# Last stage of a two-layer convolution kernel: both octets of a step share one phase of second products

## The diff under test

A step now runs: rests of the first octet, mains of the first, mains of the second, rests of the second, then the second products of both. The sums of the second octet are opened by its mains and closed by its rests, and so become ready four at a time. Model j of the first octet and model j^1 of the second use the same bank, fixed; each main of the second octet waits for the eviction of the bank. VectorE and ScalarE have their other work of a step placed anew, and both stores of a step are issued at the start of the next.

```diff
-        def hid(octet, i):
-
-            return banks[(octet + i) % BANKS][:, 0:COLS]
-
-        def acc(octet):
-
-            return banks[(octet + 1) % BANKS]
+        def hid(o, j):
+
+            return banks[(j % 2 == o) * 4 + j // 2][:, 0:COLS]
+
+        def acc(o):
+
+            return banks[o]
...
+        def wait_group(engine, step, pos):
+
+            engine.wait_ge(first_done, step * WPP + (pos + 1 if pos < OCT else pos // 4 * 4 + 4))
...
+                if step >= 1:
+                    store(step - 1, 0)
+                    store(step - 1, 1)
...
+                evict(step, 4)
+                evict(step, 6)
+                for o in range(2):
+                    residual_relu(step, o)
+                for pos in range(OCT, WPP, 2):
+                    evict(step, pos)
...
+                evict(step, 7)
+                for o in range(2):
+                    residual_sum(step, o)
+                if further:
+                    for t in range(1, WT):
+                        window_sum(step + 3, t)
+                if p + 1 < PASSES and at in W_AT:
+                    weights(p + 1, W_AT.index(at))
+                for pos in range(OCT + 1, WPP, 2):
+                    evict(step, pos)
+                for o in range(2):
+                    combine(step, o)
...
+            def second_mains(step):
+
+                wraps = 2 * (step // CHUNKS) + 1 == KT - 1
+                for j in (1, 7, 0, 6) if wraps else ORDER[4:] + ORDER[:4]:
+                    wait_evicted(step, j)
+                    main_products(step, 1, j)
...
+            def wait_evicted(step, j):
+
+                pos = ORDER.index(j ^ 1)
+                if pos % 2:
+                    pe.wait_ge(h_dve, step * OCT + pos // 2 + 1)
+                else:
+                    pe.wait_ge(h_act, step * OCT + pos // 2 + 1)
+
+            def first_rests(step):
...
+                if step >= 1:
+                    pe.wait_ge(h_act, OCT * step)
+                    pe.wait_ge(h_dve, OCT * step)
+                rest_products(step, 0, 0)
+                if step >= 1:
+                    pe.wait_ge(comb_done, 2 * step)
+                rest_products(step, 0, 1)
+
+            def second_rests(step):
+                for odd in range(2):
+                    if 2 * (step // CHUNKS) + 1 == KT - 1:
+                        pe.wait_ge(half_done, 8 * (step % CHUNKS) + 6 + 2 * odd)
+                    rest_products(step, 1, odd)
+
+            def second_phase(step, o):
...
+                for i, j in enumerate(ORDER):
+                    if o == 1 and i % 4 == 0:
+                        pe.wait_ge(h_act, OCT * step + 6 + i // 2)
+                        pe.wait_ge(h_dve, OCT * step + 6 + i // 2)
...
-            first_octet(0)
-            for octet in range(1, OCTETS):
-                first_octet(octet)
-                second_octet(octet - 1)
-            second_octet(OCTETS - 1)
+            first_rests(0)
+            for step in range(STEPS):
+                first_mains(step)
+                second_mains(step)
+                second_rests(step)
+                second_phase(step, 0)
+                second_phase(step, 1)
+                if step + 1 < STEPS:
+                    first_rests(step + 1)
```

More of the change, by code:

```diff
@@ L53 @@
 ORDER = (0, 2, 4, 6, 1, 3, 5, 7)
-ORDER_WRAPPED = (2, 4, 3, 5, 0, 6, 1, 7)
+PAIRS_WRAPPED = ((2, 4), (3, 5))
 BANKS = 8
@@ L738, in group_at @@
         def group_at(step, pos):
[L739 to L744, removed]
-        def hid(octet, i):
-            return banks[(octet + i) % BANKS][:, 0:COLS]
-        def acc(octet):
-            return banks[(octet + 1) % BANKS]
+            return step // CHUNKS * WPP + pos // OCT * OCT + ORDER[pos % OCT]
+        def hid(o, j):
+            return banks[(j % 2 == o) * 4 + j // 2][:, 0:COLS]
+        def acc(o):
+            return banks[o]
         def as_rows(a):
@@ L832, in _ @@
                 p, n = divmod(step, CHUNKS)
+                if step >= 1:
+                    store(step - 1, 0)
+                    store(step - 1, 1)
                 if step + 1 < STEPS:
                     load_y_res(step + 1)
+                    load_x_res(step + 1)
                 if step + 4 < STEPS:
                     load_window(step + 4)
[L837 to L841, removed]
                 if p + 1 < PASSES:
@@ L846, in _ @@
                         load_raw(p + 1, n // 3)
-            store(STEPS - 1, 1)
+            for o in range(2):
+                store(STEPS - 1, o)
             for o in range(2):
@@ L895, in _, with evict @@
                     relu_and_hi(u, t)
-            for step in range(STEPS):
[L897 to L912, removed]
+            def evict(step, pos):
+                n = step * WPP + pos
+                wait_group(act, step, pos)
+                wait_h_slot(act, n)
+                k = group_at(step, pos)
+                nc.scalar.activation(h[:, n % HB, :], hid(pos // OCT, k % OCT), ACT.Relu,
+                                     bias=pv("hid_b")[:, k:k + 1]).then_inc(h_act, 1)
+            for step in range(STEPS):
+                ahead = step + 2 < STEPS
+                if ahead:
+                    if step >= 1:
+                        act.wait_ge(first_done, step * WPP)
+                    for t in range(2):
+                        relu_and_hi(step + 2, t)
+                evict(step, 0)
+                evict(step, 2)
+                if ahead:
+                    relu_and_hi(step + 2, 2)
+                evict(step, 4)
[4 more added lines that the diff above has]
+                    evict(step, pos)
         @block.vector
@@ L948, in combine @@
                 c = 2 * place(step)[0] + o
-                nc.vector.scalar_tensor_tensor(res[:, o, :], acc(octet)[:, 0:COLS], pv("out_b")[:, c:c + 1],
+                nc.vector.scalar_tensor_tensor(res[:, o, :], acc(o)[:, 0:COLS], pv("out_b")[:, c:c + 1],
                                                x_res[:, step % 2, o, :], op0=ALU.add, op1=ALU.add)\
@@ L977, in _, with evict @@
                 window_sum(2, t)
+            def evict(step, pos):
+                n = step * WPP + pos
+                wait_group(dve, step, pos)
+                wait_h_slot(dve, n)
+                k = group_at(step, pos)
+                nc.vector.tensor_scalar(h[:, n % HB, :], hid(pos // OCT, k % OCT), pv("hid_b")[:, k:k + 1], 0.0,
+                                        ALU.add, ALU.max).then_inc(h_dve, 1)
             for step in range(STEPS):
                 p, at = divmod(step, CHUNKS)
[L980 to L1002, removed]
@@ L1003, in _ @@
-            combine(STEPS - 1, 1)
+                ahead, further = step + 2 < STEPS, step + 3 < STEPS
+                if ahead:
+                    lo(step + 2, 0)
+                evict(step, 1)
+                if ahead:
+                    lo(step + 2, 1)
+                evict(step, 3)
+                if further:
+                    window_sum(step + 3, 0)
+                evict(step, 5)
+                if ahead:
+                    lo(step + 2, 2)
+                evict(step, 7)
+                for o in range(2):
+                    residual_sum(step, o)
@@ L1016, in rest_products @@
                         rows = slice(q * QUARTER, (q + 1) * QUARTER)
-                        nc.tensor.matmul(hid(2 * step + o, order_of(p, o).index(j)),
-                                         w[p % 2][rows, WPP + 2 * o + odd, :],
-                                         two_rows(side[rows], tile, r + dr, NB + NB * dc), start=n == 0, stop=False)
+                        ins = nc.tensor.matmul(hid(o, j), w[p % 2][rows, WPP + 2 * o + odd, :],
+                                               two_rows(side[rows], tile, r + dr, NB + NB * dc),
+                                               start=o == 0 and n == 0, stop=o == 1 and n == 2)
+                        if o == 1 and n == 2:
+                            ins.then_inc(first_done, 1)
             def main_products(step, o, j):
@@ L1025, in main_products, with half_products @@
                 for n, (w, side) in enumerate(((w_hi, v_hi), (w_lo, v_hi), (w_hi, v_lo))):
[L1026 to L1030, removed]
+                    ins = nc.tensor.matmul(hid(o, j), w[p % 2][:, o * OCT + j, :],
+                                           two_rows(side, tile, r + dr, NB + NB * dc),
+                                           start=o == 1 and n == 0, stop=o == 0 and n == 2)
+                if o == 0:
+                    ins.then_inc(first_done, 1)
+            def half_products(step, js, halves, first):
                 p, r, _ = place(step)
@@ L1034, in half_products @@
                     for j, half in zip(js, halves):
-                        tile = o + 1 if half == upper else o
-                        dr, dc = SHIFTS[shift_of(p * WPP + o * OCT + j, tile == 2)]
-                        ins = nc.tensor.matmul(hid(2 * step + o, order_of(p, o).index(j)), w[p % 2][half, o * OCT + j, :],
```

(53 more changed lines are left out.)

## The program it belongs to

```python
def _L0_conv_ref(x, ...):              # x: 64 x 1024 x 14 x 14, float32
    ...
    out = _bn(_conv(out, w3, b3, 1, 0), g3, be3)
    out = jax.nn.softplus(residual_scale)[0] * out
    out = x + out
    return jax.nn.relu(out)

def _L1_conv_ref(x, w1, b1, w2, b2):
    NUM_MODELS = 64
    IN_CHANNELS = 16
    HIDDEN = 128
    ...
    perception = _perceive(x)          # x and its 8 neighbours, 9 * 16 rows a model
    per_g = perception.reshape(b, M, 9 * C, h, w)
    hdn = jnp.einsum('bmchw,mdc->bmdhw', per_g, w1) + b1.reshape(1, M, Hd, 1, 1)
    hdn = jax.nn.relu(hdn)
    dx = jnp.einsum('bmdhw,mcd->bmchw', hdn, w2) + b2.reshape(1, M, C, 1, 1)
    return x + dx.reshape(b, M * C, h, w)
```

## Baseline

| what | value |
|---|---|
| time, median of 3 runs | 2976.4 us (2972.25 to 2976.48) |
| profiled execution, its own time | 2983.29 us |
| profiled execution, span | 2981.5 us |
| busy: TensorE, VectorE, ScalarE, GpSimd | 96%, 60%, 49%, 20% |
| last stage, from 1080 to 2975 us: TensorE busy | 1876.80 of 1895.00 us |
| granted clock there | 1.00 |
| an eviction on VectorE, on ScalarE (mean) | 682 ns, 633 ns |

### Profiler output for the unedited kernel

How to read it: one execution, slowest core, us unless ns; L and a number is a source line. 1 busy time by engine, 2 the same in 40 slices (tenths; PEclk the granted TensorE clock), 3 DMA queues, 4 the chain that set the end, 5 groups by cost and what they waited for, 6 DMA issues and landing times.

```text
span 2981.5 us, 50360 instructions
## 1 busy us (share of the span) xinstructions
PE 2874.1 (96%) x19376; PEld 2206.7 (74%) x19376; DVE 1802.7 (60%) x2696; ACT 1461.2 (49%) x2333; POOL 606.1 (20%) x521
## 2 busy tenths in 40 slices
PE   8999799998999779999999999999999999999999
PEld 7998799997999656666666666666676666666666
DVE  5554533334555566766666666666766666666665
ACT  4443222221666445555555555555555555555553
POOL 0000332321000022222222222222222222222221
PEclk9999899999999889999999999999999999999999
DMA  6553000000445555445445454454554544544542
GB/s 224 185 185 133 10 0 1 1 1 15 173 175 194 206 173 179 159 159 176 152 163 186 158 170 159 156 175 166 170 172 154 169 161 157 172 156 156 169 159 69
DMA packets 250373, 424.72 MB, mean 142 GB/s; under 512 B 17080, under 2 KB 247480, under 8 KB 250040
## 3 DMA queue, kind: packets, MB, share of 16 engines
q1 hardware_dynamic: 250168, 421.93, 41.8%
HBM read 319.09 MB, written 102.78 MB: 141 GB/s over the span
## 4 chain that ended last, share of the span: by engine, by line
PE 64%; issue 1%; DMA 0%; DVE 0%; POOL 0%; SPq 0%; POOLq 0%
PE d_bank L1026 36%; PE d_bank L1017 13%; PE d_bank L1087 12%; PE d_bank L1037 2%; DMA d_y_win<-y_spill 0%; POOL d_v L864 0%; DVE d_w_lo L961 0%; DVE d_y_win L923 0%; DVE d_v L930 0%; DVE d_w_hi L964 0%; SPq L775 0%; SPq L815 0%; DVE d_res L949 0%; SPq L814 0%; POOLq L863 0%
## 5 line engine op out<-in xcount | busy, mean ns | idle before, releaser
L1026 PE MATMUL d_bank<-d_v,d_w_hi 128*128 128x448 f32 x3360 | 1018.5, 373 | 0.0
L907 ACT ACTIVATE d_h<-d_bank,par 128x448 f32<-128x448 f32 x896 | 566.7, 633 | 861.2 <-PE d_bank L1026 703.6
L991 DVE TENSOR_SCALAR d_h<-d_bank,par 128x448 f32<-128x448 f32 x896 | 609.1, 682 | 541.4 <-PE d_bank L1026 483.7
L864 POOL CAST d_v<-d_v 64x896 fp32r<-64x896 f32 x448 | 479.7, 1071 | 1420.2 <-ACT d_x_win L885 1378.1
L1026 PEld LDWEIGHTS d_bank<-d_v,d_w_hi 128*128 128x128 f32 x3360 | 630.9, 188 | 122.1 <-issue 69.4
L1026 PE MATMUL d_bank<-d_v,d_w_lo 128*128 128x448 f32 x1680 | 616.4, 367 | 0.0
L1017 PE MATMUL d_bank<-d_v,d_w_hi 32*128 32x448 f32 x3584 | 387.9, 414 | 58.3 <-POOL d_v L864 39.9
L1017 PEld LDWEIGHTS d_bank<-d_v,d_w_hi 32*128 32x128 f32 x3584 | 185.5, 183 | 302.5 <-issue 299.5
L1087 PE MATMUL d_bank<-d_h,d_w_out 128*32 128x448 f32 x3584 | 383.0, 545 | 0.0
L1026 PEld LDWEIGHTS d_bank<-d_v,d_w_lo 128*128 128x128 f32 x1680 | 316.0, 188 | 23.6
L484 PE MATMUL b_m<-b_v_hi,b_w_hi 128*128 128x448 f32 x672 | 249.4, 371 | 22.0 <-DVE b_v_lo L405 14.5
(11 more groups left out here) (107 smaller groups left out, 3239.3 us busy)
## 6 DMA issues: line engine op xcount, KB each, us to landing
d_x_win<-x_dram SPq DMA_DIRECT2D x84, 672.0 KB, 5.3
d_y_win<-y_spill SPq DMA_DIRECT2D x84, 672.0 KB, 7.0
y_spill<-c_y SPq DMA_DIRECT2D x28, 1792.0 KB, 6.2
d_x_res<-xr_dram SPq DMA_DIRECT2D x112, 448.0 KB, 5.2
out_dram<-d_res SPq DMA_DIRECT2D x224, 224.0 KB, 3.3
a_x<-x_dram SPq DMA_DIRECT2D x27, 1792.0 KB, 7.0
d_y_res<-y_spill SPq DMA_DIRECT2D x112, 112.0 KB
d_x_win<-x_dram SPq DMA_DIRECT2D x28, 448.0 KB, 3.6
```

Source lines behind the costliest of these rows:

```text
L864: nc.gpsimd.tensor_copy(two_rows_of_tiles(ring[half], WT, 2, r), two_rows_of_tiles(ring[half], tile, 2, r)).then_inc(mix_done, 1)
L907: nc.scalar.activation(h[:, n % HB, :], hid(n // OCT, n % OCT), ACT.Relu, bias=pv("hid_b")[:, k:k + 1]).then_inc(h_act, 1)
L991: nc.vector.tensor_scalar(h[:, n % HB, :], hid(n // OCT, n % OCT), pv("hid_b")[:, k:k + 1], 0.0, ALU.add, ALU.max).then_inc(h_dve, 1)
L1026: ins = nc.tensor.matmul(hid(2 * step + o, order_of(p, o).index(j)), w[p % 2][:, o * OCT + j, :], two_rows(side, tile, r + dr, NB + NB * d ...
```

## Timing with the edit

The edit saved 1.7% of the run time.

The changed kernel took 2923.39 us (median of 4 runs, 2915.46 to 2928.1) against 2974.32 us of the kernel before (4 runs): a ratio of 0.9826, with an interval from 0.9811 to 0.9842, or 51 us less.

A forecast was written before the change was run, and what follows sets the result against it. TensorE was taken to limit the last stage; savings of 0.6 us a step times 112 steps gave 67 us, and 4 us were allowed for uncovered evictions: 2976 - 67 + 4 gives 2913 us, range 2900 to 2943.

The forecast's parts named there:

- one combination's wait: Odd rests, last stage: waiting for the previous octet's combination, with the exposed load, is met once a step, saving 0.33 us.
- joined mains: Mains of both octets, last stage: one entry and one exit less, saving 0.18 us a step.
- joined second products: Second products of both octets, last stage: run together, they save about 0.1 us a step.
- the waits ahead of the second octet's mains: Ahead of each second-octet main: buffers were emptied some 4 us before, so a met wait costs no slot.
- The strongest way to the other side: Second octet's mains: eight new waits each expose a 0.10 us load, 0.8 us a step, about 2999 us; slower: 0.08.
- the one on the last evictions: End of a step: eight evictions in two bursts, covered by two phases of second products except some 4 us in all.
- the 0.1 us to spare: Second products: two phases cover four VectorE evictions of about 0.68 us each, 2.7 us, with about 0.1 us left.
- a slot: TensorE, last stage: a full-speed slot is 0.20 us, as two groups take 0.40 us.
- the three terms of the gain: Last stage, per step: 0.33 us from waiting, 0.18 us from mains, about 0.1 us from second products; sum 0.6 us.

## Looking back

### Why the prediction was right in its direction, and where a step of it failed

TensorE's work in the last stage is of three kinds, each with its own shape of tiles of the array: rests (32 rows), mains (128 x 128) and second products (32 columns). A change of shape is a step from one kind to the next. A step of the kernel handles two octets of 8 models; an octet's rests run in two halves, those of the even models and then those of the odd ones. An eviction takes a finished sum out of its bank, and the combination adds the residual to an octet's outputs, which the second products have summed in a bank.

The main cause of the gain: TensorE was the limit of the last stage, and the change took idle time off it and left its work as it was. The largest piece is a wait. In the kernel before, the odd rests of every octet waited for VectorE's combination of an earlier octet. In the kernel before with this wait dropped for second octets alone (their combination then reads the residual in place of the octet's sums), their rests fell from 1.79 to 1.43 us, and the time from 2972 to 2933 us: 39 us by itself, where the whole change gained 51 us. The second piece is fewer changes of shape, four a step where there were six: the mains take 0.19 us less a step and the second products 0.14 us less, some 37 us. The first octet's rests gave another 0.10 us. Against that stands a new wait, 0.27 us a step or some 30 us, without which the last stage would have become, by this estimate, some 85 us shorter in place of 55.6 us.

Point by point:

- That one combination's wait costs 0.33 us a step was right in kind, and a little small: 0.36 us by the kernel before with this one wait dropped.
- That joined mains save 0.18 us and joined second products 0.1 us held: 0.19 and 0.14 us by the starts of all steps, though the forecast had no row for its 0.1 us. That the mains save because a change of shape costs was shown by a run of the changed kernel in which the second octet's mains are parted by its even rests: two more changes cost 0.39 us a step, and although the new wait went with them, the last stage became 9.0 us longer. No run joined or parted the second products alone; their 0.14 us is read from the starts. A change shows as 0.30 us instead of 0.20 us ahead of a block's first matmul and 0.31 us after it. The Trainium skill, "TensorEngine Tiling (Array Packing)", Key Properties, says that changing the tiling mode, not just the tile, drains TensorE; the trace agrees, with about 0.2 us a change here.
- That the waits ahead of the second octet's mains cost nothing was right: 22 slots among them took 4.50 us, 0.205 us each. The banks had been emptied some 3.4 us before, where the forecast said 4 us. The strongest way to the other side, 0.8 us a step for these waits, didn't come about.
- The step that failed is the one on the last evictions: that eight of them in two bursts are covered by the two phases of second products, but for some 4 us in all. The phases cover the evictions that feed them: the two phases take 3.14 or 3.15 us in every step. But the first phase cannot begin before the first of those evictions: it sums into bank 0, where the second octet's first sum lies until ScalarE has taken it out. From the start of the last group of even rests it takes 0.50 us until that eviction begins, and 0.63 us of its own; the second products follow 0.05 us later, so after 1.19 us in all. The odd rests that should hide this, three groups of 0.2 us, are over sooner. So the passage from the rests to the second products took 1.70 us in place of 1.43 us, which is 30 us in 112 steps where 4 us were taken off. With that eviction cut to half its columns it took 1.51 to 1.52 us, and the time fell by 22 us, to 2901 us; what is left of the wait, 0.08 to 0.09 us, is the half eviction itself, which still takes 0.45 us.
- Two numbers of the forecast do not follow from what it shows. Two phases of 1.65 us less four evictions of 0.68 us leave 0.6 us, not the 0.1 us to spare; no delay until an eviction starts is named. And a slot is given as 0.20 us, while the 1.23 and 4.92 us come from 0.205 us, which is the one measured.
- In the sum: 0.6 us a step were forecast and 0.52 us came. The new wait took 0.27 us; 0.10 us came back in the first octet's rests, whose gap became shorter, and 0.09 us from the three terms of the gain, 0.36, 0.19 and 0.14 us, which were sized a little small. That the miss was only 10 us, 2913 against 2923 us, is luck: these errors went opposite ways. Why the gap in the first octet's rests is shorter was not tested: the combination ends 0.81 us after their start where it ended 0.83 us after it, and the next loads follow after 0.06 us in place of 0.11 us.

### What to carry to other kernels

When an engine is the limit, read the starts of its instructions, not its busy time: TensorE was 99% busy in the last stage (1876.80 of 1895.00 us), and this change still took 0.52 us off a step of 17 us. Before an order is turned round, list for each phase not only which data it reads but also whose buffer it writes into, and who has to empty it first: a wait that is covered as an input can stand bare as a buffer. Grouping phases of like shape pays per change, here some 0.2 us each; the two changes that went gave 0.33 us a step, about as much as the one wait on another engine, 0.36 us.

### What was not expected of the hardware

VectorE's sums that read and write plain buffers (not banks) took much longer in the mean where they were moved, with the same shapes and operands. The groups of instructions by form, last stage, before and then after (busy us, mean ns):

```profile
L923 DVE SCALAR_TENSOR_TENSOR d_y_win<-d_y_win,coef,d_x_win 128x448 f32<-128x448 f32 x324 | 219.3, 677 | 0.0
...
L938 DVE SCALAR_TENSOR_TENSOR d_y_res<-d_y_res,d_coef_sk,d_x_res 128x448 f32<-128x448 f32 x222 | 141.2, 677 | 0.0
```

```profile
L930 DVE SCALAR_TENSOR_TENSOR d_y_win<-d_y_win,coef,d_x_win 128x448 f32<-128x448 f32 x324 | 283.1, 899 | 0.0
L945 DVE SCALAR_TENSOR_TENSOR d_y_res<-d_y_res,d_coef_sk,d_x_res 128x448 f32<-128x448 f32 x222 | 223.6, 1045 | 0.0
```

The same sums take 899 and 1045 ns in the mean where they took 677 ns. The means mix sums of different lengths. These are two window sums of the step above, each by itself, with the cast of GpSimd (POOL) that ran beside the first; then the stretch around the second (PE, PEld, DVE, ACT and POOL busy, granted clock, share of the DMA engines, GB/s):

```profile
2016.54 1.21 POOL L863 CAST d_v<-d_v 64x896 fp32r<-64x896 f32 x1
2016.88 1.35 DVE L930 SCALAR_TENSOR_TENSOR d_y_win<-d_y_win,coef,d_x_win 128x448 f32<-128x448 f32 x1
2018.15 0.67 DVE L930 SCALAR_TENSOR_TENSOR d_y_win<-d_y_win,coef,d_x_win 128x448 f32<-128x448 f32 x1
...
2017.85:2018.83 0.98, 0.98 (x7) 0.83 (x5) 0.97 (x2) 0.00 (x0) 0.00 (x0) 1.00 1.04 384
```

The second sum took its usual 0.67 us while TensorE was busy and 384 GB/s were moved, so neither of these is the reason. GpSimd's casts go with the slow ones. Of the 324 window sums in the last stage 108 took 1.35 us, and each of them lies beside a cast for 0.87 us; the other 216 took 0.67 or 0.68 us and lie beside one for 0.09 us at most, though 108 of these had ScalarE at work beside them. Of the 222 residual sums 109 took 1.35 us or more, beside casts for 1.28 us or more; 109 took 0.76 us, beside casts for 0.3 to 0.6 us; the four with no cast beside them took 0.68 us.

It also matters where the operands lie. In the kernel before, 106 combinations lie beside a cast for 0.40 us and took 0.68 us; they read a bank and a plain buffer each. In the run in which the combination of second octets reads the residual in place of the bank, 105 of them lie beside a cast for as long and took 0.88 us. A cast alongside is not enough, though: 106 window sums of the kernel before ran beside casts for some 0.6 us and took 0.68 us. What in the overlap makes the difference was not tried, as these sums lie off TensorE's path in both kernels. An engine's mean time can grow by half when its work is moved in time alone; what then runs beside it is worth a look.
